# Attention with the softmax division moved from the probabilities to the output

**Profile.** One profiled execution on the slowest core, in us unless ns is written; L12 is line 12 of the kernel. 1 busy time (PEld: TensorE's weight loads), 2 busy tenths in 40 slices (PEclk: granted clock), 3 DMA queues, 4 the chain that ended last, 5 costly groups with the idle time before them and its releaser, 6 DMA issues. The chain is left out here.

```text
span 754.8 us, 18455 instructions
## 1 busy us (share of the span) xinstructions
PE 695.8 (92%) x5816; PEld 600.6 (80%) x5817; DVE 485.8 (64%) x1774; ACT 482.4 (64%) x1535; POOL 439.8 (58%) x840
## 2 busy tenths in 40 slices
PE   6573999999999999999999997999999999999885
PEld 3363799898998989989899896788788878888664
DVE  7982452534425344253443515999999999999994
ACT  4642662926529165291653806898989999999891
POOL 4646351523515245252452304989999989999993
PEclk9866799999999999999999998999999999999898
DMA  9734042232422214222141013132333415141311
GB/s 315 258 99 150 14 126 64 81 100 75 125 78 81 91 69 132 85 79 79 69 132 36 0 43 116 30 89 86 95 97 85 121 54 145 38 116 42 110 57 43
DMA packets 52309, 69.96 MB, mean 93 GB/s; under 512 B 6672, under 2 KB 44816, under 8 KB 52240
## 3 DMA queue, kind: packets, MB, share of 16 engines
q1 hardware_dynamic: 45744, 52.31, 21.4%
q0 software_dynamic: 6144, 16.79, 7.9%
q10 hardware_dynamic: 352, 0.04, 0.0%
HBM read 47.75 MB, written 16.78 MB: 85 GB/s over the span
## 5 line engine op out<-in xcount | busy, mean ns | idle before, releaser
L1075 ACT ACTIVATE a_p<-a_p,a_nmax 128x128 f32<-128x128 f32 x512 | 198.7, 395 | 36.3 <-DVE a_nmax L1104 36.0
L1006 POOL TENSOR_SCALAR a_p<-a_p,a_rsum 128x128 f32<-128x128 f32 x512 | 192.4, 391 | 19.4 <-DVE a_rsum L1112 17.1
L735 DVE TENSOR_TENSOR m_hl<-m_hf,m_hh 128x512 fp32r<-128x512 f32 x128 | 93.5, 730 | 100.0 <-ACT m_hh L692 100.0
L55 PE MATMUL m_psY<-m_w2h,m_hh 128*128 128x256 f32 x512 | 145.1, 283 | 0.0
L55 PE MATMUL m_psY<-m_w2l,m_hh 128*128 128x256 f32 x512 | 143.8, 281 | 0.0
L55 PE MATMUL m_psY<-m_w2h,m_hl 128*128 128x256 f32 x512 | 143.8, 281 | 0.0
L688 ACT ACTIVATE m_hf<-m_psF,b1T 128x512 f32<-128x512 f32 x128 | 88.1, 688 | 66.9 <-PE m_psF L55 52.5
L656 POOL CAST m_w2h<-raw 128x256 fp32r<-128x256 f32 x64 | 25.4, 397 | 178.6 <-PE m_psY L55 120.6
L1104 DVE CUSTOM_DVE_ANT_0 a_p<-a_psS,mask 128x128 f32<-128x128 f32 x512 | 116.7, 281 | 5.3 <-PE a_psS L1228 4.8
L55 PE MATMUL m_psF<-m_xh,w1h 128*128 128x512 f32 x256 | 103.8, 405 | 1.9 <-DVE m_xl L712 1.9
L55 PE MATMUL m_psF<-m_xl,w1h 128*128 128x512 f32 x256 | 102.1, 399 | 0.0
(11 more groups left out here) (190 smaller groups left out, 1368.4 us busy)
## 6 DMA issues: line engine op xcount, KB each, us to landing
raw<-in_L_ffn_w SPq DMA_DIRECT2D x16, 1024.0 KB, 5.3
y_scratch<-y SPq DMA_DIRECT2D x64, 128.0 KB, 1.7
n_xin<-in_L_attn_x SPq DMA_DIRECT2D x8, 512.0 KB, 7.5
xn_scratch<-n_xn SPq DMA_DIRECT2D x8, 512.0 KB, 7.2
a_res<-in_L_attn_x SPq DMA_DIRECT2D x8, 512.0 KB, 3.7
out<-a_res SPq DMA_DIRECT2D x8, 512.0 KB, 3.0
xnr<-xn_scratch SPq DMA_DIRECT2D x7, 512.0 KB, 5.1
b2b<-in_L_ffn_b SPq DMA_DIRECT2D x8, 128.0 KB, 4.8
```

Of the source, the lines that this page charges most:

```text
L55: last = pe.matmul(out, a, b, start=(n_start and i == 0), stop=(n_stop and i == n - 1))
L735: dve.tensor_tensor(hl[:, u // HC, u % HC, :], hf[:, u % FR, :], hh[:, u // HC, u % HC, :].bitcast(fp32), ALU.subtract).then_inc(hl_done, 1)
L1006: pool.tensor_scalar(e, e, rsum[:, r, j:j + 1], 0.0, ALU.mult, ALU.add).then_inc(norm_done, 1)
L1075: act.activation(e, e, ACT.Exp, scale=-1.0, bias=nmax[:, r, j:j + 1], accum_out=sums[:, r, j:j + 1]).then_inc(exp_done, 1)
```

**Old kernel.**

- runs: 751.17, 753.4, 758.65 us; median 753.4
- profiled execution, span: 754.8 us, 18455 instructions
- TensorE matmul busy: 695.8 us (92%)
- VectorE busy: 485.8 us (64%)
- ScalarE busy: 482.4 us (64%)
- GpSimd busy: 439.8 us (58%)
- HBM read, written: 47.75 MB, 16.78 MB

**Computes.**

```python
x = L0_attn_x                                    # (4, 1024, 256)
xn = _layernorm(x)
# attention: blocks of 64 queries against the 128 keys of their own and the previous block
scores = einsum('bhnqd,bhnkd->bhnqk', qb, k_kv) * scale      # qb: 64 x 16, k_kv: 128 x 16 per head, block
attn = softmax(where(band_mask, scores, -1e30))
ob = einsum('bhnqk,bhnkd->bhnqd', attn, v_kv)
attn_out = ob_as_rows @ w_out
# experts: each token's two rows of the experts' output, times their gates
ffn_out = sum(gate[..., None] * y[topi, pos_c], axis=1)
x = x + attn_out + ffn_out
```

**Change tried.** The probabilities stay unnormalised. Once a group, VectorE takes the reciprocals of its 16 columns of row sums, TensorE transposes them (16 x 128, into a bank of the scores), VectorE copies them out, and SyncE's queue writes them to a scratch in DRAM and reads them back spread over 16 partitions per head (two DMAs out, one in). VectorE multiplies the group's output by them as it leaves PSUM.

The values are stored in threes of 16 columns for each pair of heads: even head, zeros, odd head. The 32 columns from the first on are (even, 0), those from the second on (0, odd); the group's value product is taken with the first for the even head's 64 queries and accumulated with the second for the odd head's, both on the same 64 output columns.

GpSimd, instead of scaling the probabilities, scales the gathered expert rows by their gates, adds them to `res`, and subtracts the high part of the output from it. The gather takes its indices from `slots` directly. Waits and loops are written anew for one sequence of 128 steps. Its core:

```diff
+VP = 3 * DH
+VW = NH // 2 * VP
+def value_cols(rows):
+    return rows.rearrange("p (h s d) -> p h s d", s=3, d=DH)[:, :, 0:3:2, :]
+def pad_cols(tiles):
+    return tiles[:, :, :].rearrange("p t (h s d) -> p t h s d", s=3, d=DH)[:, :, :, 1, :]
...
-    LAG_T, LAG_C, LAG_V, LAG_O = 4, 5, 6, 7
-    LAG_I = 1
-    LAG_Y = 5
+    LAG_I, LAG_RS, LAG_T, LAG_C, LAG_SC, LAG_V, LAG_M, LAG_H = 1, 2, 3, 4, 3, 5, 7, 8
+    LAG_YS, LAG_YA, LAG_L = 5, 6, 9
...
+            def spread(n):       # SyncE
+                r = n % 2
+                sp.wait_ge(row_out, n + 1)
+                if n >= 2:
+                    sp.wait_ge(rall_in[r], 16 * (n // 2))
+                rr = rr_dram[r].rearrange("(c s) (j t) -> s c j t", s=2, j=BLK)
+                for s in range(2):
+                    sp.dma_start(rr[s], rrow[r][:, s * WIN:(s + 1) * WIN]).then_inc(rr_in[r], 16)
+                sp.wait_ge(rr_in[r], 32 * (n // 2 + 1))
+                if n >= 2:
+                    sp.wait_ge(o_full, n - 1)
+                sp.dma_start(rall[r][:, :], rr_dram[r].unsqueeze(1).broadcast_to([2 * GRP, DH, BLK * WIN]))\
+                    .then_inc(rall_in[r], 16)
...
# GpSimd
-                    for j in range(BLK):
-                        e = pr[:, r, j, :]
-                        pool.tensor_scalar(e, e, rsum[:, r, j:j + 1], 0.0, ALU.mult, ALU.add).then_inc(norm_done, 1)
...
+                    pool.tensor_scalar(yg[n % YG][:, :], yg[n % YG][:, :], m.gates[:, c:c + 1], 0.0, ALU.mult, ALU.add)\
+                        .then_inc(scaled, 1)
...
+                    pool.tensor_tensor(res[w % 2][:, tile, :], res[w % 2][:, tile, :], yg[n % YG][:, :], ALU.add)\
+                        .then_inc(acc, 1)
...
+                    pool.tensor_tensor(o_cols(oTl, n), of[:, n % 2, :], o_cols(oTh, n).bitcast(fp32), ALU.subtract)\
+                        .then_inc(o_low, 1)
...
# ScalarE
-                        act.activation(of[:, r, :, :], group_out()[:, :, 0, :], ACT.Copy, scale=parity[:, 0:1])\
-                            .then_inc(o_even, 1)
...
-                    act.activation(va[u][:, j, :], psA[bank][:, 0:D], ACT.Copy).then_inc(item_free[bank], 1)
+                    act.activation(value_cols(va[u][:, j, :]), psA[bank][:, 0:D].rearrange("p (h s d) -> p h s d", s=2, d=DH),
+                                   ACT.Copy).then_inc(item_free[bank], 1)
...
# VectorE
-                        dve.wait_ge(exp_done, (b * BS + g + 1) * BLK)
-                        dve.reciprocal(rsum[:, pair, :], sums[:, pair, :]).then_inc(rsum_done, 2)
+                    slots = slice(n % 2 * GRP, (n % 2 + 1) * GRP)
+                    dve.wait_ge(exp_done, (n + 1) * GRP * BLK)
+                    dve.reciprocal(rsum[:, slots, :], sums[:, slots, :]).then_inc(rsum_done, 1)
...
+                    dve.wait_ge(row_done, n + 1)
+                    if n >= 2:
+                        dve.wait_ge(rr_in[n % 2], 32 * (n // 2))
+                    dve.tensor_copy(rrow[n % 2][:, :], psR[0:GRP * BLK, 0:P]).then_inc(row_out, 1)
...
-                        dve.scalar_tensor_tensor(res[u][:, tile, :], yg[i % YG][:, :],
-                                                 m.gates[:, bass.ds(ub * UT + k * NT + tile, 1)],
-                                                 res[u][:, tile, :], ALU.mult, ALU.add).then_inc(acc, 1)
...
-                        dve.scalar_tensor_tensor(of[:, r, :, :], group_out()[:, :, 1, :], parity[:, 1:2],
-                                                 of[:, r, :, :], ALU.mult, ALU.add).then_inc(o_free, 1)
...
-                        dve.tensor_tensor(o_cols(oTl, g), of[:, g // GRP % 2, :, :], o_cols(oTh, g).bitcast(fp32),
-                                          ALU.subtract).then_inc(o_low, 1)
...
+                    dve.wait_ge(pv_done, n + 1)
+                    dve.wait_ge(rall_in[n % 2], 16 * (n // 2 + 1))
+                    if n >= 2:
+                        dve.wait_ge(o_low, n - 1)
+                    dve.tensor_tensor(of[:, n % 2, :], psO[:, 0:BLK * WIN], rall[n % 2][:, :], ALU.mult)\
+                        .then_inc(o_full, 1)
...
# TensorE
+                    pe.wait_ge(rsum_done, n + 1)
+                    pe.wait_ge(max_done, min(t, ALL) * BLK)
+                    pe.transpose(psR[0:GRP * BLK, 0:P],
+                                 rsum[:, n % 2 * GRP:(n % 2 + 1) * GRP, :].rearrange("p c j -> p (c j)"), m.eye[:, :])\
+                        .then_inc(row_done, 1)
...
-                        pe.wait_ge(norm_done, (b * BS + g + 1) * BLK)
+                    pe.wait_ge(exp_done, (g + 1) * BLK)
...
-                                ins = pe.matmul(psO[32 * c:32 * (c + 1), j * P:(j + 1) * P],
-                                                v[:, blk // 2, heads], pT[:, (g - GRP + 1 + c) % PTR, j, :],
-                                                start=True, stop=True)
+                        for s in range(2):
                             for c in range(GRP):
+                                ins = pe.matmul(psO[32 * c:32 * (c + 1), j * WIN:(j + 1) * WIN],
+                                                v[:, blk // 2, (mt * GRP + c) * VP + s * DH:][:, 0:2 * DH],
+                                                pT[:, (n * GRP + c) % PTR, j, s * WIN:(s + 1) * WIN],
+                                                start=s == 0, stop=s == 1)
...
+                        pe.wait_ge(row_out, n + 1)
+                    scores(t + 2)
```

More of the change, by code:

```diff
@@ L839, in attention_phase, with present @@
         done_at[at].append(i)
+    def present(w, i):
+        return 0 < w if ITEMS[i][0] == "o" else w < UNITS - 1
+    count, before = {}, [PRO // 2] * 2
+    for w in range(UNITS + 1):
+        for i in range(NI):
+            if present(w, i):
+                count[w, i] = before[i % 2]
+                before[i % 2] += 1
     PR, PTR, YG = 8, 8, 4
-    GRP = 4
     ctx = ExitStack()
@@ L859, in attention_phase @@
         rsum = sb("a_rsum", [P, PR, BLK], fp32)
+        rrow = [sb(f"a_rrow{i}", [GRP * BLK, P], fp32) for i in range(2)]
+        rall = [sb(f"a_rall{i}", [P, BLK * WIN], fp32) for i in range(2)]
         pT = sb("a_pT", [P, PTR, BLK, P], fp32)
-        of = sb("a_o", [P, 2, BLK, WIN], fp32)
+        of = sb("a_o", [P, 2, BLK * WIN], fp32)
         oTh = [sb(f"a_oTh{u}", [P, KD, UL], fp32r) for u in range(2)]
@@ L864, in attention_phase @@
         res = [sb(f"a_res{u}", [P, UT, D], fp32) for u in range(2)]
-        idx = [sb(f"a_idx{u}", [P, K, UT], u32) for u in range(2)]
         yg = [sb(f"a_yg{i}", [P, D], fp32) for i in range(YG)]
@@ L876, in attention_phase @@
         halo_in = sem("a_halo_in")
+        pads = sem("a_pads")
         s_done = sem("a_s_done")
-        max_done, exp_done, rsum_done, norm_done = (sem(f"a_{n}") for n in ("max", "exp", "rsum", "norm"))
+        max_done, exp_done, rsum_done = (sem(f"a_{n}") for n in ("max", "exp", "rsum"))
+        row_done, row_out = sem("a_row"), sem("a_row_out")
+        rr_in, rall_in = two("a_rr_in"), two("a_rall_in")
         t_done, pT_done = two("a_t_done"), two("a_pT_done")
         pv_done = sem("a_pv_done")
-        o_even, o_free, o_high, o_low = (sem(f"a_o_{n}") for n in ("even", "free", "high", "low"))
+        o_full, o_high, o_low = (sem(f"a_o_{n}") for n in ("full", "high", "low"))
         res_in, res_out = two("a_res_in"), two("a_res_out")
-        idx_done = sem("a_idx_done")
         yg_in = [sem(f"a_yg_in{i}") for i in range(YG)]
-        acc = sem("a_acc")
+        scaled, acc = sem("a_scaled"), sem("a_acc")
+        rr_dram = nc.dram_tensor("recip_scratch", (2, 2 * GRP, BLK * WIN), fp32, kind="Internal").ap()
         xnv = xn_dram.rearrange("(t p) d -> p t d", p=P)
@@ L889, in attention_phase, with lagged, group_at, ended @@
         block = ctx.enter_context(nc.Block())
[L890 to L934, removed]
+        def lagged(t, lag):
+            return t - lag if 0 <= t - lag < ALL else None
+        def group_at(t, lag):
+            g = lagged(t, lag)
+            return g // GRP if g is not None and g % GRP == GRP - 1 else None
+        def ended(t):
+            g = lagged(t, LAG_I)
+            return [] if g is None else \
+                [(g // STEPS, i) + ITEMS[i] for i in done_at[g % STEPS] if present(g // STEPS, i)]
+        def o_cols(parts, n):
+            w, i = n // (STEPS // GRP), n % (STEPS // GRP)
+            return parts[w % 2][:, i // 2, (i % 2) * BLK * WIN:(i % 2 + 1) * BLK * WIN]
         @block.sync
@@ L948, in shifts @@
                 sp.dma_start(vs[u][WIN:P, :, :], va[u][0:WIN, :, :]).then_inc(shift_in, 16)
[L950 to L990, removed]
+            def freed(w, last_two):
+                for i in last_two:
+                    sp.wait_ge(item_free[i % 2], count[w, i] + 1)
@@ new lines, in store @@
+            def store(w):
+                freed(w + 1, (O_FIRST + UT - 2, O_FIRST + UT - 1))
+                sp.dma_start(ov[:, w * UT:(w + 1) * UT, :], res[w % 2][:, :, :]).then_inc(res_out[w % 2], 16)
```

(232 more changed lines are left out.)

139 lines of the change are left out of this document (20 added, 119 removed).

**Outcome.** Change in run time: -0.35%.

The kernel with the change takes 750.89 us (median; before, timed beside it, 753.76 us). The ratio is 0.9965 with a 95% interval of 0.9949 to 0.9982: about 2.6 us faster, a third of a per cent. One of its 20 runs took 797.34 us, at a mean granted clock of 0.82, and the ratio leaves it out. The profiled execution has a span of 751.8 us where before had 754.8.

The account below looks back on a forecast made before the run. The prediction took TensorE to set the attention's pace: -16 (idle time and clock) + 6 (value products) + 5 (transposes) + 2 (trip) = -3, and a little for VectorE's slack, giving 749 us, range 734 to 767 us.

Parts of the forecast that it names:

- TensorE sets the pace, the others are what it sometimes waits for: Attention, about 460 to 740 us: TensorE busy nearly throughout, 15.1 us idle in all, sometimes waiting for VectorE, ScalarE and GpSimd.
- 10 us of idle time and 6 us of clock come back: Attention: about 10 of TensorE's 15 us idle time regained, and about 6 us from the clock, -16 us.
- The value products cost 6 us more: Value products on TensorE: doubled instructions, same streamed columns, 0.2 us more in each of 32 groups, +6 us.
- The transposes of the reciprocals cost 5 us: TensorE, one added transpose of the reciprocals a group: 32 x 0.15 us = +5 us.
- The trip stands bare behind the last group only, 2 us: Reciprocals' DRAM round trip: hidden in four steps of some 2.1 us, exposed only behind the last group, +2 us.
- The strongest way to the other side: Value products held by instruction count: 2.02 us a group, 32 us more in all, near 775 us; no separate chance given.

**Why the prediction was right.**

The prediction was 749 us, as a sum of gains and costs that nearly cancel; the kernel took 750.9 us. The mechanism held: TensorE sets the pace and gets back what it idled. That the number came so close is luck: the value products were forecast 5.4 us too dear and the trip of the reciprocals 4.9 us too cheap, and these two errors cancelled. Nor was the outcome, within 1%, the one thought most likely: it had a chance of 0.32, and faster by over 1% had 0.40.

**The main cause.** In the first seven of the eight attention units TensorE is close to full before and full after, with nearly the same work, so a change that empties the other engines can only give back TensorE's idle time and what a low clock costs it. And the new trip of the reciprocals through DRAM took most of that back where TensorE has little to do: without the trip the changed kernel would be 9.6 us faster than before (ratio 0.9873), with it it is 2.6 us faster (0.9965). Leaving out half of the value products of the changed kernel saved TensorE 0.45 us in each group and made it 11.2 us faster, so TensorE is the limit in it. The value product of each group of four steps serves as a mark. The windows from the first of them to the last of the seventh unit show what was to be had, before and then after (stretch, length, busy us of PE, PEld, DVE, ACT and POOL, then the clock and the DMA share):

```profile
478.30:716.00 237.70, 228.72 (x2689) 191.78 (x2692) 233.50 (x1196) 219.02 (x988) 219.23 (x498) 0.98 0.31 87
```

```profile
475.80:704.40 228.60, 226.74 (x3604) 194.84 (x3606) 200.91 (x1103) 206.66 (x956) 135.00 (x185) 1.00 0.41 114
```

TensorE's idle time falls from 9.0 to 1.9 us (7.1 of the 9.1 us), and its clock goes from 0.98 to 1.00. VectorE's 33 us and GpSimd's 84 us less are worth no more than that. In five units in the middle (from the fifth value group to the 25th) it is plain. These are their windows before, before with GpSimd's scaling left out, and after the change:

```profile
513.20:688.50 175.30, 170.88 (x2005) 143.36 (x2005) 172.99 (x885) 163.59 (x733) 161.71 (x366) 1.00 0.32 91
```

```profile
513.00:684.90 171.90, 170.99 (x2001) 143.25 (x2000) 168.89 (x883) 162.43 (x733) 38.91 (x46) 1.00 0.32 93
```

```profile
508.40:680.30 171.90, 171.90 (x2662) 147.59 (x2660) 150.84 (x821) 154.90 (x712) 102.51 (x141) 1.00 0.43 117
```

At a clock of 1.00 in all three, 4.4 us of TensorE's idle time came back and 1.0 us of busy time was added: 3.4 us in five units. The rest of the 9.1 us lies at the two ends of the stretch, where the clock was low before (0.80 and 0.86 from 480 to 490 us, 0.67 and 0.65 from 710 to 720).

With the trip taken out of the changed kernel it ran in 744.2 us, by the ratios 6.9 us faster, and the seven units kept their 228.6 us: the whole cost of the trip lies in the eighth unit (32.2 us with it, 25.6 without, in the profiled executions) and behind it (15.2 and 11.8). These 10.0 us are more than the 6.9, as the changed kernel's profiled execution took 2.7 us more than its median.

**"TensorE sets the pace, the others are what it sometimes waits for": right.** Leaving GpSimd's scaling out of the kernel before cut the seven units from 237.7 to 232.9 us, half of the change's gain there. Moving the expert rows off VectorE brought nothing: with them back on it the changed kernel took 752.3 us (ratio 0.9948 for 0.9965) and the seven units 229.1 us. The other 3.8 us (232.9 to 229.1) lie with what is left: the shorter way of the output (one multiply for a copy and a combination, its low half on GpSimd, one reciprocal a group), the new lags and the clock. These were not tried one by one. Nearly all of it lies at the start: from the first to the fifth value group the kernel without the scaling took 36.3 us (476.7 to 513.0), at a clock of 0.64 and 0.67 from 480 to 490 us, and the changed one 32.6 us (475.8 to 508.4), at 1.00. Why the clock fell in one and not in the other stays open.

**"10 us of idle time and 6 us of clock come back": somewhat too much.** Without the trip the changed kernel is 9.6 us faster than before; with the 0.6 and 3.5 us of TensorE's added work (next two steps), some 13.7 us came back in place of 16, an estimate by difference. The clock of the last stretches did not: both kernels have a mean of 0.91 from 680 to 740 us.

**"The value products cost 6 us more": wrong, 0.6 us.** A group's piece in the chain took 1.01 us before and 1.03 us after, with twice the instructions (32 groups x 0.02). The matmuls of the four column groups overlap: 32 instructions of 128 columns took 1.01 us, where one transpose of 128 columns takes 0.15 us (0.59 for four), and 32 times that would be 4.8. So even 64 loads and 64 matmuls in 1.03 us are held by columns and not by their count.

**"The transposes of the reciprocals cost 5 us": nearly right.** They take 0.11 us each, 32 x 0.11 = 3.5 us.

**"The trip stands bare behind the last group only, 2 us": the step that failed, 6.9 us.** It was sized too small at the end: 5.3 us from the write's issue to the multiply, 2.5 us of it after the value product was done (737.1 to 739.66), and by the run without the trip 3.4 us. And it was missed in the eighth unit. There TensorE has no next unit to project, so nothing fills a wait; and the trip for the seventh unit's last group took 9.2 us (700.68 to 709.87), standing behind 1.25 MB of loads on SyncE's queue, where I had allowed four steps of some 2.1 us, 8.4 us. VectorE stood still for 2.0 us, TensorE was then idle for 2.8 us, and the clock fell after it:

```profile
705.00:710.00 5.00, 3.84 (x45) 3.10 (x43) 2.86 (x17) 3.58 (x20) 2.81 (x4) 1.00 0.30 86
710.00:715.00 5.00, 3.11 (x74) 2.80 (x74) 4.73 (x29) 4.67 (x24) 3.84 (x6) 0.81 0.18 55
715.00:720.00 5.00, 5.00 (x31) 4.49 (x31) 1.38 (x10) 2.02 (x10) 1.28 (x2) 0.50 0.10 29
```

From 715 to 720 us TensorE is full at 0.50 of the clock, the level of 1.2 GHz; the score products of two steps, 1.09 us elsewhere, take 2.01 us there. Without the trip the clock is 1.00 from 704.3 to 729.9 us:

```profile
704.30:729.90 25.60, 20.99 (x435) 17.85 (x427) 22.68 (x120) 19.91 (x98) 16.43 (x24) 1.00 0.16 50
```

The order of the DMAs alone does not mend this: with these loads sent behind the reciprocals the write landed in 1.8 us and not 5.6, but the kernel took 752.1 us (ratio 0.997), as TensorE then waited for the values in the loads.

Of a DMA the Trainium skill ("DMA: Bandwidth & Descriptors", section "Anatomy of one DMA", which tells of GpSimd's path) gives a fixed cost of about 2.0 us whatever the size. Two DMAs one behind the other would by it take an estimated 4 us and the bytes' share. The trace shows 2.41 us from the write's issue to the read's and 2.86 us from there to the multiply, 5.3 us in all: on SyncE's queue it agrees roughly, from above.

The strongest way to the other side, value products held by the count of instructions (775 us), did not happen: a group took 1.03 us and not 2.02.

**What to carry to other kernels.**

Before you empty engines, add up the idle time of the one that sets the pace, stage by stage: here 9.0 us in 237.7, and 33 us less of VectorE and 84 us less of GpSimd bought only that and a somewhat higher clock. A trip through DRAM that hides in the steady part is paid for where the pacing engine runs out of other work: look at the last unit and the end by themselves, and at the loads that share the trip's queue. A new order of DMAs can put a wait elsewhere, and that is no gain: with the loads behind the reciprocals, the reciprocals' write took 1.78 us, but the values then took 6.53 us.

**What the runs showed of the hardware that was not expected.**

Twice as many matmuls of half the columns cost nearly the same: in four column groups, 16 fp32 matmuls of 128 x 32 by 128 columns took 1.01 us, 32 of them by 64 columns 1.03 us, and only the first 16 of those 32, with the odd heads' left out, 0.58 us.

VectorE's multiply-add of the expert rows (two inputs in SBUF) took 588 ns (475 to 705 us) while GpSimd was scaling the probabilities, 477 ns in the kernel before without that scaling, and 488 ns with the rows back on VectorE after the change; the copy out of PSUM hardly changed (660, 667 and 660 ns). The Trainium skill ("GPSIMD Engine Reference", section "Key points") says that GpSimd shares its SBUF interfaces with VectorE and contends with instructions that have two inputs in SBUF. The trace agrees, with 111 ns of 588. These are the rows, before, and then without the scaling:

```profile
L1138 DVE SCALAR_TENSOR_TENSOR a_res<-a_yg,gates,a_res 128x256 f32<-128x256 f32 x52 | 30.6, 588 | 1.7 <-DMA a_yg<-y_scratch,a_idx 1.5
```

```profile
L1135 DVE SCALAR_TENSOR_TENSOR a_res<-a_yg,gates,a_res 128x256 f32<-128x256 f32 x53 | 25.3, 477 | 0.9 <-DMA a_yg<-y_scratch,a_idx 0.9
```

The four last projections are the same 24 matmuls in every kernel. They took 3.26 us before, and 5.48 us after the change, where TensorE had been idle for 4.39 us ahead of them and the clock was 0.54 from 740 to 745 us. The kernel without the trip has the same 5.48 us, though TensorE was idle for only 1.88 us ahead of them, less than the 2.10 us before; its clock was 0.58 from 730 to 735 us. These 2.2 us of the +5.4 us behind the last group are thus the clock's, and not the trip's; what lowered the clock there is not shown.
